# A graph kernel's histogram part: four wide row buffers, the bias add on VectorE, power and shift a step over

## The chip, the cores and the metric

The kernel runs on one NeuronCore of one Trainium2 chip. Its engines are TensorE (PE; its weight loads are shown apart as PEld), VectorE (DVE), ScalarE (ACT), GpSimd (POOL) and SyncE (SP), which here only issues DMAs. Each engine takes its own instructions in order and waits on semaphores for the others. The metric is the time of one execution on the device, in microseconds; lower is better.

## The reference

Four graph layers run one after the other on 50,000 nodes of 128 features with 12,500 edges, each followed by a layer norm of `x + layer(x)`:

```python
x = _layernorm(x + _L0_gnn_ref(x, edge_index, edge_attr_128, ...))   # an MLP on edges, mean per node, an MLP on nodes
x = _layernorm(x + _L1_gnn_ref(x, edge_index, L1_gnn_W))             # normalised sum over neighbours
x = _layernorm(x + _L2_gnn_ref(x, edge_index, edge_type_8, ...))     # two rounds with a GRU cell
x = _layernorm(x + _L3_gnn_ref(x, edge_index, ...))                  # sorted neighbours, batch norm, twice
```

The part that matters here is the first layer. For a node that no edge ends at, the aggregate is zero, so its new row is

```python
out = jax.nn.elu(concat([x, 0]) @ W2a + b2a) @ W2b + b2b
x1  = _layernorm(x + out)
```

The kernel computes this for all nodes densely ("dense groups" of 512 nodes) and mends the few nodes with edges later. Beside it, it has to order the edges by node, since the edge list comes unordered at one of its ends, and has to bring the features of each edge's source together with the edge's own attributes.

## The kernel before, in words

The change lies in one block of the program, from about 41 us to about 900 us of the profile. The block ends with a barrier for all engines. One list, `plan` (L574 to L591), sets the order of the work for every engine: `follow` walks it, and each engine runs its own function of each entry's name.

- 25 entries `hist`: VectorE makes one-hot rows of the edges' keys (L873, L874), and TensorE adds them up to a histogram of edges per node (L746). Beside that, POOL fetches the source rows of 512 edges with four indirect DMAs (`fetch`, L683), SP loads the edges' attributes into the other half of the same buffer (`load_attr`, L614) and stores both as rows of 256 values to `pair_tab` (`store_pair`, L622). This is a "wide row", and there are two buffers, `pair[0]` and `pair[1]`. `fetch` and `load_attr` of group g wait until the store of group g-2 has landed.
- one entry `table`: VectorE turns the histogram into a table of positions (L883 to L922), SP stores it to `node_tab` (L609), and POOL reads it for each edge with indirect DMAs (`note`, L691). Two dense entries follow it.
- 108 entries `rank`: the edges get their rank, in which VectorE, ScalarE and TensorE take part, and POOL reads the table (`note`, L694) and writes each edge's record to its place (`place`, L701). Four of these entries, or slots, belong to one group of edges; a slot has two notes and two placements on POOL.
- 104 entries `dense`, number k = 0 to 103, spread among the others: one behind every second `hist` (k = 0 to 11), two behind the table (12 and 13), and 90 between the 108 ranks.

A dense group g passes through the dense steps k = g to g+6, and this staggering is what the diff edits. SP loads x at k = g. TensorE's first product and ScalarE's exponential stand at k = g, VectorE's ELU (L1014) at g+2, TensorE's second product (L798) at g+3. At g+4 VectorE adds x (`residual1`), takes mean and variance (`stats1`) and adds epsilon (`eps`, L1010). POOL raises it to the power -1/2 at g+5 (`power`, L728), VectorE makes the shift from it, also at g+5 and as the last thing of its step (`shift`, L985), ScalarE then scales (`scale1`, L822), and SP stores at g+6.

For groups below `POOL_BIAS`, which is 11, POOL adds the output bias to x ahead of that (`add_bias`, L722, at k = g+3), and VectorE adds this sum to TensorE's result (L992). For the groups from 11 on VectorE adds x (L995) and then the bias (L1000) itself. SP's load of x for group g goes into one of three buffers, so it waits for the instruction that read x of group g-3: for the first groups this is POOL's bias add, later VectorE's residual add.

Of the kernel before, what the change touches and what calls it, by code (L numbers as in the profile page):

```python
# [167 lines left out]
def build(nc, a, out):  # L168
    ctx = ExitStack()
    with ctx:  # L170
# [123 lines left out]

        sets = [[sem(f"even{n}") for n in range(60)], [sem(f"odd{n}") for n in range(60)]]
# [66 lines left out]
        with nc.Block() as block:  # L362
# [142 lines left out]
         hidd, reld, elud, xbd, y1d, r1d, st1d, epsd, powd, shd, x1d) = ph.sems(31)  # L505
# [3 lines left out]
        attr_in, pair_out = ph.sems(2), ph.sems(2)  # L509
        noted, stored, fetched = gat_a, sca_a, gat_b  # L510
# [6 lines left out]
        def landed_tiles(g):  # L517

            return 16 * sum(len(pair_tiles(n)) for n in range(g % 2, g + 1, 2))
# [5 lines left out]
        def attr_landed(g):  # L525

            return 16 * sum(len(attr_parts(n)) for n in range(g % 2, g + 1, 2))
# [55 lines left out]
        POOL_BIAS = taken - 3  # L583
# [19 lines left out]
        with nc.Block() as block:  # L603

            @block.sync
            def _(sp):
# [7 lines left out]
                def load_attr(g):  # L614
                    if g >= 2:
                        sp.wait_ge(pair_out[g % 2], attr_landed(g - 2))
                    for a0, a1, n in attr_parts(g):
                        at = g * GR + a0 * P
                        sp.dma_start(pair[g % 2][0:n, a0:a1, D:2 * D],
                                     a["edge_attr"][at:at + (a1 - a0) * n, :].rearrange("(j p) d -> p j d", p=n)).then_inc(attr_in[g % 2], 16)  # L620

                def store_pair(g):  # L622
                    landed(sp, fetched[g % 2], landed_tiles(g))
                    sp.wait_ge(attr_in[g % 2], attr_landed(g))
                    for a0, a1, n in attr_parts(g):
                        at = g * GR + a0 * P
                        sp.dma_start(pair_tab[at:at + (a1 - a0) * n, :].rearrange("(j p) d -> p j d", p=n),
                                     pair[g % 2][0:n, a0:a1, :]).then_inc(pair_out[g % 2], 16)
# [12 lines left out]
                def load_x(g):  # L641
                    if g - 3 < POOL_BIAS:
                        after(sp, xbd, g - 3)
                    else:
                        after(sp, added, g - 3 - POOL_BIAS)
# [21 lines left out]
                for g in range(PAIRS - 2, PAIRS):  # L667
                    sp.wait_ge(pair_out[g % 2], attr_landed(g))
# [8 lines left out]
            def _(pool):  # L677
# [5 lines left out]
                def fetch(g):  # L683
                    if g >= 2:
                        pool.wait_ge(pair_out[g % 2], attr_landed(g - 2))
                    for j, n in pair_tiles(g):
                        t = g * J + j
                        nc.gpsimd.indirect_dma_start(pair[g % 2][0:n, j, 0:D], None, a["x"],
# [340 lines left out]
        for u in range(2):  # L1029
            fetched[u].end(landed_tiles(PAIRS - 1 - (PAIRS - 1 - u) % 2))  # L1030
# [2285 lines left out]
```

## Time and profile before

| | before |
|---|---|
| three runs, median | 4159.62 us |
| lowest and highest | 4153.79 and 4160.36 us |
| the profiled execution's own time | 4162.3 us |
| its span | 4160.5 us |
| mean granted TensorE clock | 0.937 of full |
| busy in the span: PE, DVE, ACT, POOL | 82%, 77%, 58%, 65% |

A row of the timeline tells when an instruction started, how long it was busy, and in brackets how long its engine had stood idle before it and which instruction ended that wait. A name such as `pair<-in_x,ix` is output, arrow, inputs, with buffer numbers left out. Idle time put down to "issue" is time in which the engine waited for nothing that the profile shows. SPq is SP's queue of DMAs: a row there is the issue of a transfer, not the transfer.

### The profile page before, as it was taken

How to read it: one execution, taken by the hardware profiler on the slowest of the kernel's cores; microseconds unless marked ns; L12 is line 12 of the kernel's file. 1: busy time of each engine (PE TensorE's matmuls, PEld its weight loads, DVE VectorE, ACT ScalarE, POOL GpSimd, SP SyncE). 2: the span in 40 equal slices, each digit the busy share in tenths (PEclk: the TensorE clock that was granted, in tenths of full speed). 3: DMA queues.
4: the chain of work that ended last, by engine and by line, in shares of the span. 5: the costliest groups of instructions: out<-in, count | busy, mean ns of one | idle time of the engine just before them, and what ended most of it. 6: DMA issues, size and time to landing. Idle time of an engine off the chain costs nothing. (4 is left out here: it accounts for less than half of the span.)

```text
span 4160.5 us, 56092 instructions
## 1 busy us (share of the span) xinstructions
PE 3395.2 (82%) x14893; PEld 2118.8 (51%) x14893; DVE 3210.2 (77%) x7606; ACT 2415.7 (58%) x4976; POOL 2692.4 (65%) x2442
## 2 busy tenths in 40 slices
PE   4678888858996664999889999997799589587984
PEld 3456666635665554444445555554344378464431
DVE  4668888867997886556559999999688599696874
ACT  1279898855775886233367777776133266223852
POOL 4768888857653554777558787787477543462556
PEclk9889999979998997999999999999899799898997
DMA  5645545445554776445333443433344288694983
GB/s 158 210 126 150 142 142 150 143 132 133 142 137 127 245 246 192 119 140 151 117 102 127 132 128 128 134 127 112 107 132 138 85 256 272 135 196 134 304 256 105
DMA packets 491272, 646.11 MB, mean 155 GB/s; under 512 B 73139, under 2 KB 246802, under 8 KB 490960
## 3 DMA queue, kind: packets, MB, share of 16 engines
q1 hardware_dynamic: 429520, 552.32, 42.5%
q0 software_dynamic: 55744, 89.67, 10.0%
q8 instruction: 124, 2.03, 0.2%
q14 instruction: 188, 1.54, 0.1%
q10 hardware_dynamic: 5696, 0.55, 0.1%
HBM read 414.68 MB, written 231.26 MB: 155 GB/s over the span
## 5 line engine op out<-in xcount | busy, mean ns | idle before, releaser
L1254 PE MATMUL ps<-big,Whh 128*128 128x512 f32 x1176 | 536.8, 593 | 0.9 <-ACT big L1459 0.5
L1674 PE MATMUL ps<-big,We 128*128 128x512 f32 x800 | 353.7, 595 | 6.3 <-DVE big L1824 4.8
L1254 PEld LDWEIGHTS ps<-big,Whh 128*128 128x128 f32 x1176 | 212.3, 190 | 214.5 <-issue 211.7
L791 PE MATMUL ps<-agg,W2a 128*128 128x512 f32 x392 | 214.0, 661 | 95.7 <-ACT hid L815 67.9
L1287 POOL TENSOR_TENSOR big<-big 128x512 f32<-128x512 f32 x196 | 245.6, 1275 | 70.3 <-ACT big L1281 70.3
L701 POOL DMA_INDIRECT meta<-me,rank_ix x196 | 232.3, 1185 | 60.5 <-issue 54.4
L1824 DVE SCALAR_TENSOR_TENSOR big<-r2N,zN 128x512 f32<-128x512 f32 x400 | 254.5, 689 | 10.0 <-ACT zN L1735 4.9
L694 POOL DMA_INDIRECT me<-node_tab,ix x198 | 205.5, 1038 | 69.5 <-issue 43.6
L1674 PEld LDWEIGHTS ps<-big,We 128*128 128x128 f32 x800 | 150.5, 191 | 189.0 <-issue 182.1
L1297 POOL TENSOR_TENSOR big<-big 128x512 f32<-128x512 f32 x98 | 141.5, 1464 | 160.9 <-DVE big L1292 160.9
L1272 DVE SCALAR_TENSOR_TENSOR big<-ps,bhh,hid 128x512 f32<-128x512 f32 x196 | 146.2, 746 | 104.5 <-ACT hid L1265 100.8
L1264 ACT ACTIVATE hid<-ps,brz 128x512 f32<-128x512 f32 x196 | 134.7, 687 | 135.0 <-PE ps L1254 129.7
L347 DVE BATCH_NORM_STATS2 stats<-rN 128x6 f32<-128x256 f32 x542 | 200.7, 420 | 4.8
L1763 ACT ACTIVATE win<-hid 128x512 f32<-128x512 f32 x50 | 31.5, 630 | 293.7 <-DVE hid L1842 293.7
L1204 DVE TENSOR_SCALAR zN<-rN,stats,rstd 128x128 f32<-128x128 f32 x392 | 200.2, 571 | 1.3 <-POOL rstd L1196 1.3
L822 ACT ACTIVATE yN<-rN,shq,rsq 128x128 f32<-128x128 f32 x264 | 108.5, 481 | 146.9 <-DVE shq L985 146.8
L2762 PEld LDWEIGHTS ps<-big,hid 128*128 128x128 f32 x1600 | 187.8, 195 | 6.5
L2762 PE MATMUL ps<-big,hid 128*128 128x128 f32 x1600 | 189.7, 278 | 0.0
L779 PE MATMUL ps<-big,hotrow 128*128 128x256 f32 x784 | 180.4, 383 | 10.7 <-ACT hotrow L837 10.6
L2358 POOL DMA_INDIRECT xN<-x_tab,ix x100 | 94.7, 947 | 136.9 <-DVE yN L2489 61.3
L2721 POOL DMA_INDIRECT xN<-x_tab,ix x100 | 97.8, 978 | 116.9 <-PE ps L2744 83.1
L779 PEld LDWEIGHTS ps<-big,hotrow 128*128 128x128 f32 x784 | 148.2, 192 | 47.2 <-ACT hotrow L837 18.1
(436 smaller groups left out, 10487.2 us busy)
## 6 DMA issues: line engine op xcount, KB each, us to landing
xN<-x_tab SPq DMA_DIRECT2D x196, 256.0 KB, 3.5
h_tab<-yN SPq DMA_DIRECT2D x124, 256.0 KB, 2.4
krow<-key_row SPq DMA_DIRECT2D x100, 256.5 KB, 4.5
agg<-in_xt SPq DMA_DIRECT2D x98, 256.0 KB, 3.4
big<-x_tab SPq DMA_DIRECT2D x98, 256.0 KB, 4.2
x_tab<-hid SPq DMA_DIRECT2D x98, 256.0 KB, 2.8
agg<-x_tab SPq DMA_DIRECT2D x98, 256.0 KB, 2.9
x_tab<-zN SPq DMA_DIRECT2D x98, 256.0 KB, 2.1
```

Of the source, the lines that this page charges most:

```text
L347: last = nc.vector.bn_stats(st[:, j:j + 2, :].rearrange("p r s -> p (r s)"), rows[:, j * D:(j + 2) * D].rearrange("p (r d) -> p d r", r=2))
L694: nc.gpsimd.indirect_dma_start(me[:, t, f:f + 4], None, node_tab, at_index(which, i, j)).then_inc((done or noted[i % 2]).sem, 16)
L701: nc.gpsimd.indirect_dma_start(meta[k], bass.IndirectOffsetOnAxis(ap=rank_ix[:, k, t:t + 1], axis=0), me[:, t, :], None).then_inc(stored[k ...
L779: last = nc.tensor.matmul(LOOK[j // 2][:, (j % 2) * LO:(j % 2 + 1) * LO], hotrow[k][:, h, j * P:(j + 1) * P], R[:, k, h, :], start=(h == 0 ...
L791: nc.tensor.matmul(HB[h][:, :], W2a[:, 0, h * P:(h + 1) * P], xt[g % 4], start=True, stop=True).then_inc(hidd, 1)
L1204: last = nc.vector.tensor_scalar(self.y[u][:, j, :], self.r[u][:, j, :], self.st[u][:, j, 1:2], self.rs[u][:, j, :], SUB, MUL)
L1254: last = nc.tensor.matmul(bank[:, :], Whh[:, l, c * D:(c + 1) * D], h, start=True, stop=not both)
L1272: nc.vector.scalar_tensor_tensor(self.n[u], A[u][:, :], bhh[:, self.l, 2:3], self.rz[u][:, 0, :], ADD, MUL).then_inc(first, 1)
L1287: nc.gpsimd.tensor_tensor(self.d[u], h[u], self.n[u], SUB).then_inc(self.dd, 1)
L1674: last = nc.tensor.matmul(MS[:, :], We[:, l * NTYPE + t, :], masked[g % 2][:, t, :], start=(t == 0), stop=(t == NTYPE - 1))
L1824: last = nc.vector.scalar_tensor_tensor(masked[u][:, t, :], types[u], float(t), hs[u], EQ, MUL)
L2762: last = nc.tensor.matmul(OUT[u][:, spans[j]], ranked[u][m][:, spans[j]], weightI[l][m], start=(m == 0), stop=(m == TOP - 1))
```

## The change

Three edits in the same block.

1. `wide` has four buffers for wide rows: `pair[0]`, `pair[1]` and two views of `hid_d`, tiles of the same size that stand unused in this block. Fetch and attribute load of group g now wait for the store of group g-4. The fetches of the four buffers count on four semaphores.
2. POOL's `add_bias` and the limit `POOL_BIAS` are gone. VectorE adds x and bias itself for all 98 groups, and the load of x waits for VectorE's residual add in all of them.
3. `power` stands at k = g+4 instead of g+5, the same step in which VectorE makes the variance. VectorE's `shift` keeps its step k = g+5 but moves from the end of the step to its beginning.

```diff
+        fetch_s = [gat_b[0], gat_b[1], sca_b[1], Swdge(sem("fetch"))]
...
-        attr_in, pair_out = ph.sems(2), ph.sems(2)
-        noted, stored, fetched = gat_a, sca_a, gat_b
+        attr_in, pair_out = ph.sems(4), ph.sems(4)
+        wide = [*pair, *(t[:, :, :].rearrange("p c (j d) -> p (c j) d", j=2) for t in hid4)]
+        noted, stored, fetched = gat_a, sca_a, fetch_s
...
         def landed_tiles(g):
-            return 16 * sum(len(pair_tiles(n)) for n in range(g % 2, g + 1, 2))
+            return 16 * sum(len(pair_tiles(n)) for n in range(g % 4, g + 1, 4))
...
         def attr_landed(g):
-            return 16 * sum(len(attr_parts(n)) for n in range(g % 2, g + 1, 2))
+            return 16 * sum(len(attr_parts(n)) for n in range(g % 4, g + 1, 4))
...
-        POOL_BIAS = taken - 3
...
                 def load_attr(g):
-                    if g >= 2:
-                        sp.wait_ge(pair_out[g % 2], attr_landed(g - 2))
+                    if g >= 4:
+                        sp.wait_ge(pair_out[g % 4], attr_landed(g - 4))
...
                 def load_x(g):
-                    if g - 3 < POOL_BIAS:
-                        after(sp, xbd, g - 3)
-                    else:
-                        after(sp, added, g - 3 - POOL_BIAS)
+                    after(sp, added, g - 3)
...
                 def fetch(g):
-                    if g >= 2:
-                        pool.wait_ge(pair_out[g % 2], attr_landed(g - 2))
+                    if g >= 4:
+                        pool.wait_ge(pair_out[g % 4], attr_landed(g - 4))
                     for j, n in pair_tiles(g):
                         t = g * J + j
-                        nc.gpsimd.indirect_dma_start(pair[g % 2][0:n, j, 0:D], None, a["x"],
-                                                     bass.IndirectOffsetOnAxis(ap=ix[0:n, IX_SRC, t:t + 1], axis=0)).then_inc(fetched[g % 2].sem, 16)
+                        nc.gpsimd.indirect_dma_start(wide[g % 4][0:n, j, 0:D], None, a["x"],
+                                                     bass.IndirectOffsetOnAxis(ap=ix[0:n, IX_SRC, t:t + 1], axis=0)).then_inc(fetched[g % 4].sem, 16)
...
-                def add_bias(g):
-                    after_ring(pool, x_in, g, 16)
-                    after(pool, r1d, g - 2)
-                    nc.gpsimd.tensor_tensor(flat(xb[g % 2]), flat(xd[g % 3]), flat(b2b_less), ADD).then_inc(xbd, 1)
-
...
                 def dense(k):
-                    staged(k - 3, POOL_BIAS, add_bias)
-                    staged(k - 5, NG, power)
+                    staged(k - 4, NG, power)
...
                 def residual1(g):
                     after(dve, y1d, g)
                     after(dve, x1d, g - 2)
-                    if g < POOL_BIAS:
-                        after(dve, xbd, g)
-                        nc.vector.tensor_tensor(flat(r1[g % 2]), OUT0[g % 2][:, :], flat(xb[g % 2]), ADD).then_inc(r1d, 1)
-                    else:
-                        after_ring(dve, x_in, g, 16)
-                        nc.vector.tensor_tensor(flat(r1[g % 2]), OUT0[g % 2][:, :], flat(xd[g % 3]), ADD).then_inc(added, 1)
+                    after_ring(dve, x_in, g, 16)
+                    nc.vector.tensor_tensor(flat(r1[g % 2]), OUT0[g % 2][:, :], flat(xd[g % 3]), ADD).then_inc(added, 1)
...
                 def bias1(g):
-                    if g >= POOL_BIAS:
-                        after(dve, added, g - POOL_BIAS)
-                        nc.vector.tensor_tensor(flat(r1[g % 2]), flat(r1[g % 2]), flat(b2b_less), ADD).then_inc(r1d, 1)
+                    after(dve, added, g)
+                    nc.vector.tensor_tensor(flat(r1[g % 2]), flat(r1[g % 2]), flat(b2b_less), ADD).then_inc(r1d, 1)
...
                 def dense(k):
+                    staged(k - 5, NG, shift)
                     staged(k - 4, NG, residual1)
                     staged(k - 2, NG, elu)
                     staged(k - 4, NG, bias1)
                     staged(k - 4, NG, stats1)
                     staged(k - 4, NG, eps)
-                    staged(k - 5, NG, shift)
```

What this does to the engines' order shows at three places. On POOL, around the last two dense steps ahead of the table and the two behind it, before (fetches into `pair`, `rsq` is the power, `xb` the bias add, `me` the notes):

```order
L722 TENSOR_TENSOR xb<-xN,b2b_less 128x512
L728 TENSOR_TENSOR rsq<-veq,mhalf 128x4
L688 DMA pair<-in_x,ix 128x128 x8
L722 TENSOR_TENSOR xb<-spare_x,b2b_less 128x512
L728 TENSOR_TENSOR rsq<-veq,mhalf 128x4
L688 DMA pair<-in_x,ix 128x128
L688 DMA pair<-in_x,ix 84x128
L694 DMA me<-node_tab,ix 128x4 x10
L722 TENSOR_TENSOR xb<-xN,b2b_less 128x512
L728 TENSOR_TENSOR rsq<-veq,mhalf 128x4
L722 TENSOR_TENSOR xb<-xN,b2b_less 128x512
L728 TENSOR_TENSOR rsq<-veq,mhalf 128x4
```

and now:

```order
L722 TENSOR_TENSOR rsq<-veq,mhalf 128x4
L687 DMA hid_d<-in_x,ix 128x128 x8
L722 TENSOR_TENSOR rsq<-veq,mhalf 128x4
L687 DMA pair<-in_x,ix 128x128
L687 DMA pair<-in_x,ix 84x128
L693 DMA me<-node_tab,ix 128x4 x10
L722 TENSOR_TENSOR rsq<-veq,mhalf 128x4 x2
L693 DMA me<-node_tab,ix 128x4 x2
```

The bias adds are gone, each power stands one dense step further up, and behind the ten notes stand two powers in a row.

On VectorE, in one slot of the rank part, before (`hid<-hid` is the ELU, `shq` the shift, `big<-iota_lo,ef` the rank's one-hot rows):

```order
L874 TENSOR_SCALAR big<-iota_lo,ef 128x256 x4
L995 TENSOR_TENSOR rN<-ps,xN 128x512
L1014 SCALAR_TENSOR_TENSOR hid<-hid 128x1024
L1000 TENSOR_TENSOR rN<-rN,b2b_less 128x512
L347 BN_STATS stats<-rN 128x6 x2
L1010 TENSOR_SCALAR veq<-stats 128x4
L985 SCALAR_TENSOR_TENSOR shq<-stats,rsq 128x4
L874 TENSOR_SCALAR big<-iota_lo,ef 128x256 x4
```

and now:

```order
L867 TENSOR_SCALAR big<-iota_lo,ef 128x256 x4
L978 SCALAR_TENSOR_TENSOR shq<-stats,rsq 128x4
L984 TENSOR_TENSOR rN<-ps,xN 128x512
L1002 SCALAR_TENSOR_TENSOR hid<-hid 128x1024
L988 TENSOR_TENSOR rN<-rN,b2b_less 128x512
L349 BN_STATS stats<-rN 128x6 x2
L998 TENSOR_SCALAR veq<-stats 128x4
L867 TENSOR_SCALAR big<-iota_lo,ef 128x256 x4
```

The same instructions; the shift stands ahead of the residual add instead of behind `veq`, the variance.

On SP, ahead of the node table's store (the first row is the load of x for dense step 11; `odd23` counts POOL's bias adds, `odd35` VectorE's residual adds), before:

```order
L649 DMA spare_x<-in_x 128x512 [waits odd23]
L653 DMA agg<-in_xt 128x512 [waits odd20]
L657 DMA x_tab<-xN 128x512 [waits odd30]
L627 DMA pair_tab<-pair 128x4x256 [waits odd52,gather_b1]
L619 DMA pair<-in_edge_attr 128x128 [waits odd53]
L619 DMA pair<-in_edge_attr 84x128
L627 DMA pair_tab<-pair 128x256 [waits odd51,gather_b0]
L627 DMA pair_tab<-pair 84x256
L612 DMA node_tab<-big 128x2x1024 [waits odd7]
```

and now:

```order
L648 DMA spare_x<-in_x 128x512 [waits odd35]
L652 DMA agg<-in_xt 128x512 [waits odd20]
L656 DMA x_tab<-xN 128x512 [waits odd29]
L629 DMA pair_tab<-hid_d 128x4x256 [waits odd53,fetch]
L621 DMA pair<-in_edge_attr 128x128 [waits odd54]
L621 DMA pair<-in_edge_attr 84x128
L629 DMA pair_tab<-pair 128x256 [waits odd50,gather_b0]
L629 DMA pair_tab<-pair 84x256
L614 DMA node_tab<-big 128x2x1024 [waits odd7]
```

The order is the same. The first row now waits for VectorE's residual add of group 8, which VectorE has in dense step 12, behind its part of the table.

## Rows read from the trace of the kernel before

**Rows 1.** Busy by stretch: length; PE, PEld, DVE, ACT, POOL busy; clock, DMA, GB/s.
```profile
94.00:200.00 106.00, 65.27 (x372) 42.75 (x372) 69.53 (x279) 25.90 (x54) 86.47 (x81) 0.82 0.72 218
...
500.00:600.00 100.00, 82.49 (x442) 61.37 (x440) 82.18 (x269) 88.19 (x162) 82.22 (x75) 0.98 0.48 140
```

**Rows 2.** POOL's waits, 41 to 240 us: total us, times, longest.
```profile
POOL me L694 <- DMA node_tab<-big: 18.3, 1, 18.3
POOL pair L688 <- DMA pair_tab<-pair: 12.5, 10, 4.0
```

**Rows 3.** Timeline of POOL: start, us, engine, line, op, count, idle before.
```profile
42.14 1.15 POOL L688 DMA_INDIRECT pair<-in_x,ix  x1 [0.17 <-issue]
...
104.28 1.28 POOL L722 TENSOR_TENSOR xb<-xN,b2b_less 128x512 f32<-128x512 f32 x1
...
117.29 1.06 POOL L728 TENSOR_TENSOR rsq<-veq,mhalf 128x4 f32<-128x4 f32 x1
...
196.46 1.03 POOL L728 TENSOR_TENSOR rsq<-veq,mhalf 128x4 f32<-128x4 f32 x1
```

**Rows 4.** Timeline of VectorE (DVE), 93 to 239 us.
```profile
93.91 0.69 DVE L992 TENSOR_TENSOR rN<-ps,xb 128x512 f32<-128x512 f32 x1 [14.90 <-POOL xb L722]
...
131.77 0.16 DVE L985 SCALAR_TENSOR_TENSOR shq<-stats,rsq 128x4 f32<-128x4 f32 x1 [3.53 <-POOL rsq L728]
...
138.42 0.68 DVE L992 TENSOR_TENSOR rN<-ps,xb 128x512 f32<-128x512 f32 x1
...
197.53 0.16 DVE L985 SCALAR_TENSOR_TENSOR shq<-stats,rsq 128x4 f32<-128x4 f32 x1 [3.52 <-POOL rsq L728]
...
200.08 0.42 DVE L886 COPY big<-ps 128x256 f32<-128x256 f32 x1 [0.70 <-PE ps L746]
...
238.40 0.17 DVE L1010 TENSOR_SCALAR veq<-stats 128x4 f32<-128x4 f32 x1
```

**Rows 5.** Timeline of SP's queue, 196 to 215 us.
```profile
196.54 0.35 SPq L649 DMA_DIRECT2D spare_x<-in_x  x1
...
198.36 0.70 SPq L619 DMA_DIRECT2D pair<-in_edge_attr  x1
...
203.05 0.80 SPq L627 DMA_DIRECT2D pair_tab<-pair  x2
...
214.07 0.38 SPq L612 DMA_DIRECT2D node_tab<-big  x1
```

**Rows 6.** Timeline of POOL, 218 to 236 us.
```profile
218.35 0.98 POOL L694 DMA_INDIRECT me<-node_tab,ix  x1 [18.34 <-DMA node_tab<-big]
...
230.57 1.27 POOL L722 TENSOR_TENSOR xb<-xN,b2b_less 128x512 f32<-128x512 f32 x1
...
235.24 1.02 POOL L694 DMA_INDIRECT me<-node_tab,ix  x1 [0.19 <-issue]
```

**Rows 7.** POOL's waits, 240 to 860 us.
```profile
POOL rsq L728 <- DVE shq L985: 14.3, 3, 7.6
```

**Rows 8.** Groups on POOL, 240 to 850 us: count, busy, mean ns, idle before.
```profile
L701 POOL DMA_INDIRECT meta<-me,rank_ix x175 | 207.2, 1184 | 53.1 <-issue 49.2 <-ACT yN L822 2.7 <-ACT xN L822 1.2
L694 POOL DMA_INDIRECT me<-node_tab,ix x186 | 193.1, 1038 | 47.9 <-issue 40.3 <-DMA me<-node_tab,ix 3.7 <-DVE rank_ix L970 3.7
```

**Rows 9.** Timeline of POOL at 515 us.
```profile
515.79 1.42 POOL L701 DMA_INDIRECT meta<-me,rank_ix  x1 [0.30 <-issue]
```

**Rows 10.** Timeline of VectorE, 513 to 536 us.
```profile
513.94 0.69 DVE L995 TENSOR_TENSOR rN<-ps,xN 128x512 f32<-128x512 f32 x1
...
515.67 0.69 DVE L1000 TENSOR_TENSOR rN<-rN,b2b_less 128x512 f32<-128x512 f32 x1
...
517.19 0.17 DVE L1010 TENSOR_SCALAR veq<-stats 128x4 f32<-128x4 f32 x1
...
532.07 0.42 DVE L954 SCALAR_TENSOR_TENSOR F_bc<-ps,big 128x256 f32<-128x256 f32 x1
...
535.95 0.68 DVE L995 TENSOR_TENSOR rN<-ps,xN 128x512 f32<-128x512 f32 x1
```

More of the change, by code:

```diff
@@ L504, in build @@
         (hoth, histd, cum, tot, off, offs, start_, tabs, own_d, has_d, map_d, hot, hotT, looked, counted, based, eqd, radd, base_w, ranked,
-         hidd, reld, elud, xbd, y1d, r1d, st1d, epsd, powd, shd, x1d) = ph.sems(31)
+         hidd, reld, elud, y1d, r1d, st1d, epsd, powd, shd, x1d) = ph.sems(30)
         tab_st, mv_set, squared, squared_hi, hot_hi, added, filled, pads_out = ph.sems(8)
@@ L614, in load_attr @@
                 def load_attr(g):
-                    if g >= 2:
-                        sp.wait_ge(pair_out[g % 2], attr_landed(g - 2))
+                    if g >= 4:
+                        sp.wait_ge(pair_out[g % 4], attr_landed(g - 4))
                     for a0, a1, n in attr_parts(g):
                         at = g * GR + a0 * P
-                        sp.dma_start(pair[g % 2][0:n, a0:a1, D:2 * D],
-                                     a["edge_attr"][at:at + (a1 - a0) * n, :].rearrange("(j p) d -> p j d", p=n)).then_inc(attr_in[g % 2], 16)
+                        sp.dma_start(wide[g % 4][0:n, a0:a1, D:2 * D],
+                                     a["edge_attr"][at:at + (a1 - a0) * n, :].rearrange("(j p) d -> p j d", p=n)).then_inc(attr_in[g % 4], 16)
                 def store_pair(g):
-                    landed(sp, fetched[g % 2], landed_tiles(g))
-                    sp.wait_ge(attr_in[g % 2], attr_landed(g))
+                    landed(sp, fetched[g % 4], landed_tiles(g))
+                    sp.wait_ge(attr_in[g % 4], attr_landed(g))
                     for a0, a1, n in attr_parts(g):
@@ L627, in store_pair @@
                         sp.dma_start(pair_tab[at:at + (a1 - a0) * n, :].rearrange("(j p) d -> p j d", p=n),
-                                     pair[g % 2][0:n, a0:a1, :]).then_inc(pair_out[g % 2], 16)
+                                     wide[g % 4][0:n, a0:a1, :]).then_inc(pair_out[g % 4], 16)
                 def hist(i):
@@ L666, in _ @@
                 follow(hist=hist, table=table, dense=dense, rank=lambda at: quarters(at, first=((0, rows),)))
-                for g in range(PAIRS - 2, PAIRS):
-                    sp.wait_ge(pair_out[g % 2], attr_landed(g))
+                for g in range(PAIRS - 4, PAIRS):
+                    sp.wait_ge(pair_out[g % 4], attr_landed(g))
                 sp.wait_ge(filled, 1)
@@ L1028, in build @@
         noted_pad.end(32)
-        for u in range(2):
-            fetched[u].end(landed_tiles(PAIRS - 1 - (PAIRS - 1 - u) % 2))
+        for u in range(4):
+            fetched[u].end(landed_tiles(PAIRS - 1 - (PAIRS - 1 - u) % 4))
         for s in stored:
```

## The prediction, made before the changed kernel ran

> **What bounds the kernel now.** I read the stretches first, to see whether the part that the diff touches is limited by an engine. It runs from 41 us to about 900 us and is closed by a barrier, so what it gains or loses is passed on whole. In its second half (the rank part) POOL is busy 82 us of every 100 and in its first half (the histogram part) 86 of 106 [rows 1]. That is less than full only because POOL pauses some 0.3 us between two indirect DMAs: idle time that is put down to issue, 49.2 us ahead of 175 placements [rows 8]. With these pauses POOL is full in both halves; no other engine is. POOL's other waits are what a change can win: 12.5 us for buffers `pair` to be stored, 18.3 us for the node table [rows 2], and 14.3 us for VectorE just behind it [rows 7].
>
> Then the timeline of POOL in the histogram part [rows 3]. A dense step there is eight fetches, one bias add (1.28 us) and one power (1.04 us). Power 0 starts at 117.29 and power 6 at 196.46: six steps of 13.2 us. VectorE does its share of a step in less: it waits 14.90 us for the first bias and 3.53 us for the power in each later step [rows 4]. So POOL sets the pace up to the table, which VectorE starts at 200.08 [rows 4]; the store of the node table, SP's next entry, follows at 214.07 [rows 5], and POOL's first note 4.3 us after that [rows 6].
>
> **The change part by part, to the table.** Terms are against the profiled execution: 4162.3 us, 1.8 us more than its span of 4160.5.
>
> Four wide buffers: the ten waits of 12.5 us would have been pauses of 0.3 anyway, so 9.5 us go, 9.0 of them ahead of step 4. Nothing takes their place: pair g waits for the store of pair g-4, four pairs of 5 us earlier, while the stored data stayed away at most 4.0 us beyond the two-buffer limit.
>
> Bias adds off POOL: eleven of about 1.23 us from start to start; eight lie ahead of the table.
>
> Power a step earlier: power 0 now stands behind 40 fetches instead of 48. From the first fetch (42.14) to the second bias (104.28) are 62.1 us; less 9.0 of stalls and 1.2 for the first bias, power 0 starts at 94.0. VectorE waits for no POOL result before, so it has group 0's variance by about 83.
>
> Period: 13.2 less 1.23 for the bias, less 0.4 for the shorter lockout explained below: 11.6 us. VectorE needs 6.6 for two histogram steps (131.85 to 138.42, [rows 4]) and 3.4 for the dense step (513.94 to 517.36, [rows 10]), 10.0 with nothing to wait for; it stays covered. The eleven new adds on VectorE (0.69 each, [rows 10]) cost nothing there for that reason; without POOL's cover they would cost 7.6 us.
>
> Power 6 then starts at 94.0 + 6 x 11.6 = 163.6. VectorE's last dense step ahead of the table now needs only this one, and needs it at its head: 1.07 us to see it, 3.4 of dense work, and the 2.4 us from shift to table (197.69 to 200.08, [rows 4]) put the table at 170.5 instead of 200.08. That is 29.5 us, of which about 9 are stalls, 10 biases and lockout, and the rest the power and shift that no longer stand ahead of it.
>
> **What the change adds: a wait on SP.** The load of x for step 11 used to wait for POOL's bias add (196.54, ahead of the table). Now it waits for VectorE's residual add of the *next* dense step, which VectorE does behind the table. Behind this load on SP stand the loads and store of the step (1.8 us), the last attribute loads with their landing (198.36 to 203.05, 4.7 us), the last pair stores (0.8) and then the node table, all in [rows 5]. With 0.8 us for shift and residual it leaves 8.0 us after the table is ready, instead of 0.1. POOL waits for it and so does all that follows. First note: 218.35 - 29.5 + 7.9 = 196.8.
>
> Ten notes take 12.2 us (218.35 to 230.57) with power 8 right behind, without the two biases [rows 6]: power 8 at 209.0, VectorE's variance 9 at 209.0 + 1.07 + 3.4 = 213.5. Before it was at 238.57 [rows 4]: VectorE is 25 us ahead. POOL starts the rank part's first note at 214.7 instead of 235.24 [rows 6], 20.5 ahead, with one power (1.2) already behind it. POOL then had 14.3 us of waits for VectorE [rows 7], so its own limit there is 36 us of gain. VectorE's 25 decides, and I take 2 off, because POOL's power now waits for VectorE in the same step and VectorE for POOL's previous one: **23 us** at the first placements. Bounds 18 (POOL's lead alone, less 2) and 30 (the table's 29.5).
>
> **The rank part.** Its number of POOL instructions is the same and POOL had no wait of size in it. What can change is the lockout. The plain length of an indirect DMA is about 0.98 us, but placements take 1.184 and notes 1.038 on average, over 175 and 186 of them [rows 8]: 36 + 11 = 47 us, with some 9 more on the powers. The row of 515.79 shows how: a placement that starts 0.12 us into VectorE's bias add takes 1.42 us [rows 9, 10], until that add ends and then its plain length. Most of it is from the 1.22 us ELU step `hid<-hid`.
>
> The order moves the ELU. Where POOL leads, VectorE now sees the power 1.07 us after its start and goes at once into residual and ELU, so the ELU occupies 1.75 to 2.95 us after the power's start. POOL's DMAs start at 1.2 and 2.55 after it: one is held 0.3 to 0.4 us a step instead of 0.65 on average. Over the some 80 steps that would be up to 22 us. Where VectorE is late nothing changes: a slot with 3.9 us of rank work (532.07 to 535.95, [rows 10]) and 3.4 of dense work stands against POOL's 6.9, two notes, two placements, four pauses and a power [rows 8]. I take half, **10 us**, with ends of +22 and, if each ELU is met at its beginning by a DMA (1.1 a step), -35.
>
> The Trainium skill ("SBUF — State Buffer", section "Who interferes with whom") says that the shared port pair is an exclusive lock and infers that `tensor_tensor` does not hold up descriptor generation. By it the moved biases would cost POOL's fetches nothing. The trace differs: 0.44 us in the row of 515.79. The measurement decides; the price is small, at most 11 x 0.5 = 5 us, and the period of 11.6 has room for 0.1 a step of it.
>
> **Sum.** 23 + 10 = 33 us: 4162.3 - 33 = 4129.3. The three runs have a median of 4159.62, 2.7 below the profile; half of that off gives 4128.
>
> **The rivals.**
> 1. Only the front gain. The lockout stays at its 56 us or rises a little, since ELU and DMAs have nearly the same period as before. For it: half of the slots are those in which VectorE is late. Against: the shift's place fixes the ELU behind the power. 23, down to 10 us with 13 more lockout: 4137 to 4150, middle 4139.
> 2. The alignment holds in nearly every step: 23 + 22 = 45 and a little from the tail, 4115. Against: VectorE's late slots.
> 3. Slower. In the slots with 3.9 us of rank work on VectorE its dense step ends 7.3 us after the last one, and POOL's power of the same step, which before took an older variance, must wait, since POOL gets there after 6.9. Of 108 slots 27 are such: at 0.4 that is 11 us; at 1.1, if part of the power's answer (1.07) comes into the loop too, 30. With 30 lost and 23 gained it ends at 4169. It decides from 23/27 = 0.85 us a slot. Against: one slot in six has no dense step and gives POOL's queue and VectorE time to part again, and VectorE's other slots are shorter than POOL's.
> 4. Not what it says: the front gain is given back where another engine turns out to pace the rank part (ScalarE is busy 88 of 100, [rows 1]). Then 0 to 8 us: 4156. Against: ScalarE's time is no limit until 12% are gone.
>
> **How the numbers follow.** Forecast (gain of 26 to 40) 0.50; rival 1 0.25; rival 2 0.12; rival 3 0.06; rival 4 0.04; the rest, a front gain that falls short of 18, 0.03. The time of a likely case is uncertain by 4 us from table and ports alone. For 8 in 10 I go from 4113 (rival 2) to 4149 (the far end of rival 1). A measurement here can tell about 0.2%, 8.3 us, from no change. Faster by more: forecast, rivals 1 and 2 and part of the rest, 0.89; within: 0.05; slower: 0.06.
>
> **What would show it.** Right: no wait `pair_tab<-pair` on POOL; powers 11.6 us apart up to the table; the table starts near 170; the node table's store stands about 8 us behind the last table instruction; first note near 197; POOL's placements below 1.184 on average. Wrong: powers in the rank part that wait for `veq` (rival 3), a mean of placements and notes as before (rival 1), or a VectorE that waits for ScalarE's or TensorE's results in the rank part (rival 4).

## The result, and the profile after

| | before | after |
|---|---|---|
| median of four runs | 4158.82 us | 4127.53 us |
| lowest and highest | 4153.79 and 4160.36 | 4123.79 and 4128.74 |
| profiled execution, span | 4162.3, 4160.5 | 4127.35, 4125.6 |
| granted TensorE clock | 0.937 | 0.935 |

The ratio is 0.9923, with a 95% interval of 0.9907 to 0.9938: 31.3 us faster. The prediction was 4128.0 us, in a range of 4113 to 4149.

Line numbers moved: fetch is L687 now, note L693, place L700, power L722, shift L978, residual L984, bias L988, variance L998, ELU L1002.

POOL's timeline after, with the same columns as [rows 3, 6]: start, duration, engine, line, operation, count, idle time before it.

```profile
94.66 1.05 POOL L722 TENSOR_TENSOR rsq<-veq,mhalf 128x4 f32<-128x4 f32 x1
...
106.29 1.04 POOL L722 TENSOR_TENSOR rsq<-veq,mhalf 128x4 f32<-128x4 f32 x1
...
196.60 0.98 POOL L693 DMA_INDIRECT me<-node_tab,ix  x1 [16.55 <-DMA node_tab<-big]
...
208.95 1.04 POOL L722 TENSOR_TENSOR rsq<-veq,mhalf 128x4 f32<-128x4 f32 x1
213.64 1.01 POOL L722 TENSOR_TENSOR rsq<-veq,mhalf 128x4 f32<-128x4 f32 x1 [3.65 <-DVE veq L998]
214.82 1.02 POOL L693 DMA_INDIRECT me<-node_tab,ix  x1 [0.17 <-issue]
...
263.34 1.56 POOL L700 DMA_INDIRECT meta<-me,rank_ix  x1 [0.30 <-issue]
...
859.67 0.97 POOL L700 DMA_INDIRECT meta<-me,rank_ix  x1 [0.30 <-issue]
```

The powers start at 94.66 and 106.29 (117.29 and 130.69 before), the first note at 196.60 instead of 218.35 [rows 6], the rank part's first note at 214.82 instead of 235.24, the first placement at 263.34 instead of 285.65 and the last one at 859.67 instead of 897.18. So 22.3 us were gained up to the first placement and 15.2 in the rank part. The next block begins 37.5 us earlier; the very last stages give 2 to 3 us of that back.

VectorE's timeline after, beside [rows 4]:

```profile
165.03 0.16 DVE L978 SCALAR_TENSOR_TENSOR shq<-stats,rsq 128x4 f32<-128x4 f32 x1 [0.94 <-POOL rsq L722]
...
170.83 0.42 DVE L879 COPY big<-ps 128x256 f32<-128x256 f32 x1 [0.71 <-PE ps L739]
...
183.77 1.06 DVE L915 SCALAR_TENSOR_TENSOR big<-spare_win,big 128x512 f32<-128x512 f32 x1
...
184.74 0.68 DVE L984 TENSOR_TENSOR rN<-ps,spare_x 128x512 f32<-128x512 f32 x1
...
210.02 0.16 DVE L978 SCALAR_TENSOR_TENSOR shq<-stats,rsq 128x4 f32<-128x4 f32 x1 [21.87 <-POOL rsq L722]
...
213.39 0.17 DVE L998 TENSOR_SCALAR veq<-stats 128x4 f32<-128x4 f32 x1
```

The table starts at 170.83 instead of 200.08. Behind it VectorE stands idle for 21.87 us, as the next power is queued on POOL behind ten notes, and these behind the node table. The queue of SP shows why the node table is late, beside [rows 5]:

```profile
185.44 0.34 SPq L648 DMA_DIRECT2D spare_x<-in_x  x1
...
187.26 1.81 SPq L621 DMA_DIRECT2D pair<-in_edge_attr  x2
191.45 0.80 SPq L629 DMA_DIRECT2D pair_tab<-pair  x2
192.29 0.38 SPq L614 DMA_DIRECT2D node_tab<-big  x1
```

The last instruction of the table starts at 183.77, and the store of the table is issued at 192.29: the load of x at 185.44 waited for the residual add of 184.74, and all else stands behind it. The groups on POOL, 240 to 850 us, beside [rows 8]:

```profile
L700 POOL DMA_INDIRECT meta<-me,rank_ix x190 | 201.4, 1060 | 57.2 <-issue 55.9 <-DVE shq L978 0.7 <-DVE rank_ix L963 0.6
L693 POOL DMA_INDIRECT me<-node_tab,ix x178 | 195.2, 1096 | 46.1 <-issue 41.1 <-DMA me<-node_tab,ix 3.7 <-DVE rank_ix L963 0.6
L722 POOL TENSOR_TENSOR rsq<-veq,mhalf 128x4 f32<-128x4 f32 x82 | 90.3, 1102 | 22.2 <-DVE veq L998 20.5
```

A placement takes 1.060 us instead of 1.184; a note takes more, 1.096 instead of 1.038. POOL's waits for VectorE in this stretch are 20.5 us for the variance, where the kernel before has 14.3 for the shift [rows 7]. None of them lies between 260 and 814 us. 11.4 us stand ahead of the first placement and 9.1 in the last slots from 814 us on; the kernel before waits as long for VectorE in its last slots (9.2 us from 854 us on), but behind the end of this stretch.

### The profile page after: what moved, and what is told of

Its sections match the earlier page's. It is cut to its first block and busy times, and to the rows that moved or that the text cites. A ratio compares the mean times of both kernels' runs of the same rounds, so it can differ in the third digit from the quotient of the medians.

```text
span 4125.6 us, 56084 instructions
## 1 busy us (share of the span) xinstructions
PE 3396.9 (82%) x14893; PEld 2135.4 (52%) x14893; DVE 3209.0 (78%) x7617; ACT 2414.6 (59%) x4976; POOL 2661.0 (65%) x2431
## 5 line engine op out<-in xcount | busy, mean ns | idle before, releaser
L693 POOL DMA_INDIRECT me<-node_tab,ix x198 | 215.9, 1091 | 67.9 <-issue 46.1
L700 POOL DMA_INDIRECT meta<-me,rank_ix x196 | 207.4, 1058 | 58.7 <-issue 57.0
L784 PE MATMUL ps<-agg,W2a 128*128 128x512 f32 x392 | 198.5, 631 | 12.0 <-DMA agg<-in_xt 9.7
L791 PE MATMUL ps<-W2b,hid 128*128 128x128 f32 x1056 | 145.3, 297 | 46.6 <-DVE rN L988 46.6
L2346 POOL DMA_INDIRECT xN<-x_tab,ix x100 | 94.8, 948 | 136.4 <-DVE yN L2477 60.7
L791 PEld LDWEIGHTS ps<-W2b,hid 128*128 128x128 f32 x1056 | 140.6, 210 | 65.9 <-DVE hid L1002 60.3
```

What stands on the lines that cost most here:

```text
L693: nc.gpsimd.indirect_dma_start(me[:, t, f:f + 4], None, node_tab, at_index(which, i, j)).then_inc((done or noted[i % 2]).sem, 16)
L700: nc.gpsimd.indirect_dma_start(meta[k], bass.IndirectOffsetOnAxis(ap=rank_ix[:, k, t:t + 1], axis=0), me[:, t, :], None).then_inc(stored[k ...
L784: nc.tensor.matmul(HB[h][:, :], W2a[:, 0, h * P:(h + 1) * P], xt[g % 4], start=True, stop=True).then_inc(hidd, 1)
L791: last = nc.tensor.matmul(OUT0[g % 2][:, spans[j]], hid1[g % 3][:, c, spans[j]], W2b[:, c, :], start=(c == 0), stop=(c == 1))
```

## The experiments

The profiles start the first fetch at slightly different times (38.9 to 42.1 us), so I measure two lengths in each: **front**, from POOL's first fetch to its first placement, and **rank**, from the first placement to the last. "Sum" is front and rank against before (855.0 us); "time" is the median against the median of before on the same chip. Medians of before there were 4159.79 (first group of runs), 4163.47 (second) and 4161.76 (third), so a time that an expectation below names is to be read as a difference.

| kernel | front | rank | placement, mean | sum | time | ratio, 95% |
|---|---|---|---|---|---|---|
| before | 243.5 | 611.5 | 1.185 | | | |
| after | 221.3 | 596.3 | 1.058 | -37.4 | -31.3 | 0.9923 (0.9907 to 0.9938) |
| e_wide | 234.0 | 612.3 | 1.189 | -8.7 | -7.7 | 0.9986 (0.9978 to 0.9995) |
| e_bias | 287.0 | 610.6 | 1.188 | +42.5 | +45.8 | 1.0116 (1.0101 to 1.0131) |
| e_wide_bias | 231.0 | 610.8 | 1.190 | -13.3 | -12.9 | 0.9972 (0.9960 to 0.9984) |
| e_power | 232.7 | 599.3 | 1.071 | -23.1 | -23.6 | 0.9946 (0.9933 to 0.9959) |
| e_two | 239.5 | 597.3 | 1.062 | -18.3 | -17.3 | 0.9960 (0.9946 to 0.9973) |
| e_pool_bias | 225.0 | 596.6 | 1.057 | -33.5 | -35.3 | 0.9921 (0.9907 to 0.9935) |
| e_sp_first | 212.7 | 598.5 | 1.058 | -43.8 | -41.0 | 0.9901 (0.9886 to 0.9917) |
| e_both_first | 209.7 | 598.9 | 1.069 | -46.5 | -42.7 | 0.9895 (0.9879 to 0.9911) |
| e_one_first | 208.4 | 598.0 | 1.072 | -48.7 | -49.2 | 0.9882 (0.9867 to 0.9897) |
| e_shift_end | 221.8 | 613.9 | 1.135 | -19.4 | -16.9 | 0.9959 (0.9946 to 0.9973) |
| e_elu_last | 218.3 | 632.4 | 1.300 | -4.3 | -2.2 | 0.9995 (0.9986 to 1.0004) |
| e_elu_psum | 216.2 | 581.1 | 1.037 | -57.7 | -57.9 | 0.9857 (0.9842 to 0.9872) |

Sum and time agree within some 6 us in every row: what is gained or lost between first fetch and last placement comes through to the end.

### One part of the change alone

**Four buffers**, `pair[g % 2]` to `wide[g % 4]` and nothing else.

> The kernel before with one part of the change: the wide rows go through four buffers instead of two. Theory: POOL's ten waits of 12.5 us for stored buffers go, less 0.3 us of pause each, and as POOL paces the part up to the node table the first placement comes 9 us earlier (276.6 instead of 285.65) and the run ends at 4148 to 4151. Rival A (the stalls were slack that another engine needed anyway): 4157 to 4160. Rival B (more than the stalls, since the steps fall differently against VectorE): 4140 to 4146.

The front is 9.5 us shorter and the rank part the same: the stalls were on the path, at the price of the sum's first term. In time the kernel is 7.7 us shorter, a little less than the 8.6 to 11.6 us that the expectation comes to.

**Bias on VectorE**, two buffers:

```diff
 def load_x(g):          # SP
-    if g - 3 < POOL_BIAS: after(sp, xbd, g - 3)
-    else: after(sp, added, g - 3 - POOL_BIAS)
+    after(sp, added, g - 3)
 def dense(k):           # POOL
-    staged(k - 3, POOL_BIAS, add_bias)
```

> The kernel before with one part of the change: VectorE adds the bias in every dense group and POOL in none, two wide buffers and the old places of power and shift. Theory: slower. The load of x on SyncE now waits for VectorE's residual add of a later dense step, the pair stores stand behind this load, and with two buffers POOL's fetches wait for the pair stores: some 4 to 9 us in each of the eight steps up to the table against 1.2 us saved on each bias. First placement 20 to 45 us later than 285.65; the run ends at 4180 to 4220. Rival (POOL is only relieved of eleven adds): 4146 to 4150.

It makes the kernel slower by 46 us. SP's queue, then POOL's timeline of this run show how:

```profile
139.90 0.34 SPq L646 DMA_DIRECT2D xN<-in_x  x1
...
141.28 0.38 SPq L627 DMA_DIRECT2D pair_tab<-pair  x1
```

```profile
136.22 0.98 POOL L685 DMA_INDIRECT pair<-in_x,ix  x1 [0.30 <-issue]
146.17 0.94 POOL L685 DMA_INDIRECT pair<-in_x,ix  x1 [8.97 <-DMA pair_tab<-pair]
```

The load of x at 139.90 waited for VectorE's residual add (139.19 in this run), the pair store stands behind it, and with two buffers POOL stands still for 8.97 us until that store has landed. Over the part this wait grows from 12.5 us [rows 2] to

```profile
POOL pair L685 <- DMA pair_tab<-pair: 66.3, 13, 9.8
```

**Four buffers and bias.**

> The kernel before with two parts of the change, four wide buffers and the bias in VectorE, power and shift in their old places. Theory (the bias alone cost 43 us up to the first placement, because fetches waited for pair stores that stand behind the load of x; with four buffers they have 25 us for it): the first placement stands 230 to 240 us behind the first fetch (before 243.5, buffers alone 234.0, bias alone 286.9), rank part as before at 610 to 613 us, and the run ends at 4140 to 4153. Rival (the late load of x holds the pace by itself): 4165 to 4190.

The same bias move, worth -43 us in the front with two buffers, is worth +3.0 with four (234.0 to 231.0). The pair stores still stand behind the load of x, but POOL has no wait for them in this run. What stays is the late node table: here POOL waits 25.7 us for it.

**Power and shift**, two buffers, bias on POOL:

```diff
 def dense(k):           # POOL
-    staged(k - 5, NG, power)
+    staged(k - 4, NG, power)
 def dense(k):           # VectorE
+    staged(k - 5, NG, shift)
     staged(k - 4, NG, residual1)
 ...
     staged(k - 4, NG, eps)
-    staged(k - 5, NG, shift)
```

> The kernel before with one part of the change: POOL's power and VectorE's shift stand one dense step earlier, VectorE's shift at the head of its step; two buffers, biases on POOL. Theory: power 6 instead of power 7 is the last that VectorE needs ahead of the table, so the first placement comes about 10 us earlier, and the rank part, in which this kernel does the same as the changed one, is 10 to 15 us shorter by the lockout: 4133 to 4140. Rival (the rank part's gain needs the bias on VectorE): rank part as before, 4147 to 4150.

10.8 us in the front and 12.2 in the rank part, 23 in all. This part alone brings most of the change, and 12.2 of the 15.2 us that the rank part gains; the rival falls.

### One part taken out of the change

> The changed kernel with the two wide buffers of before instead of four: bias on VectorE, power and shift in the new places. Theory (the wide rows' buffers are what makes the rest affordable): pair stores stand on SyncE behind the load of x, which now waits for a residual add on VectorE; with two buffers POOL's fetches wait for these stores. As power comes early, the wait is shorter than with the old order, but 1 to 2 us a step come back beside the 9.5 us of before: 11 to 25 us slower than the changed kernel, 4139 to 4152. Rival (only the 9.5 us of stalls return): 4135 to 4138.

Going back to two buffers costs 18.2 us of front, twice the stalls of the kernel before; `pair_tab` waits come to 25.3 us. The rival (9.5) falls.

> The changed kernel with the bias adds of the first eleven groups back on POOL: four buffers, power and shift in the new places. Theory: POOL has 1.2 us more in each of eight steps up to the table (about 10 us), but the load of x no longer waits for VectorE behind the table, so the node table's store follows the table at once (8 us earlier relative to it): the two nearly cancel, first placement within -2 to +6 us of 263.3, and the run ends at 4126 to 4133. Rival (the biases' time is lost and the store's wait was hidden): 4136 to 4140.

Putting the bias back on POOL costs 3.7 us of front, and no difference to the changed kernel can be measured. The powers stand 12.8 us apart instead of 11.6, but the node table's store no longer waits: POOL's idle time for the table is 7.6 us instead of 16.6. The two cancel, as expected.

So the parts don't add. Alone their fronts are -9.5, +43.4 and -10.8, a loss of 23.1; together they gain 22.2.

### The new wait on SP

`e_sp_first` takes the load of x for dense step 11, which stood ahead of the node table's store on SP, and issues it right behind that store:

```diff
 def table(_):           # SP
     ...node table's store...
+    load_x(HELD)        # HELD is dense step 11
 def dense(k):
-    staged(k, NG, load_x)
+    if k != HELD:
+        staged(k, NG, load_x)
```

> The changed kernel with one edit: SyncE issues the node table's store before the load of x for dense step 11, which there waits from 171 to 185.44 us for VectorE's residual add behind the table. Theory (this wait stands on the path: POOL waits 16.6 us for the node table, and all that follows waits for POOL): the store goes out about 7 us earlier, at 185, POOL's first note starts near 189 instead of 196.6, the first placement 6 to 8 us earlier than 263.3, and the run ends at 4120 to 4122. Rival A (VectorE decides the first placements, since it has waited 21.9 us for POOL's power and catches up late): the first placement moves by less than 2 us, 4126 to 4129. Rival B (the load of x for step 11, now later, is itself late for the residual add that needs it): a new wait of VectorE on x, and no gain.

SP's queue in this run:

```profile
182.52 0.37 SPq L615 DMA_DIRECT2D node_tab<-big  x1
...
183.11 0.34 SPq L650 DMA_DIRECT2D spare_x<-in_x  x1
```

```profile
187.37 0.98 POOL L696 DMA_INDIRECT me<-node_tab,ix  x1 [9.66 <-DMA node_tab<-big]
```

POOL waits 9.66 us for the table instead of 16.55, and the front is 8.6 us shorter: the price that the prediction put on this wait (7.9) was on the path to the full. Both rivals fall. That x comes late is no harm, since the residual add that needs it is steps away.

VectorE's 21.87 us of idle time were the next question. `e_both_first` moves two powers ahead of the ten notes and of POOL's wait for the node table, `e_one_first` one:

```diff
+        POWER_FIRST = (taken - 2, taken - 1)    # e_one_first: (taken - 2,)
 def table(_):           # POOL
+    for k in POWER_FIRST: power(k - 4)         # the staged call leaves these out
     pool.wait_ge(tab_st, 16)
     for j in range(J): note(0, j)
```

> As the run with the node table's store first on SyncE, and besides it POOL does its powers 8 and 9 ahead of the ten first notes instead of behind each of the two dense steps after them. Theory: power 8 then needs nothing from the table and starts during POOL's wait for the node table, VectorE's idle time of 21.9 us between its residual add (184.74) and its shift (210.02) shrinks to a few us, the rank part's first note starts 5 to 6 us earlier again, near 201 to 203, and the run ends 13 to 20 us below the changed kernel: 4108 to 4115. Rival: POOL, which is full from the first note on, gains only what the two waits for a variance (3.65 and 0.86 us) and the node table cost it: 4118 to 4121. Second rival: power 9 waits for a variance that VectorE makes only behind the table, holds the notes up by it, and the gain is zero or a loss (4127 to 4132).

> The run with the node table's store first on SyncE, and only power 8 ahead of POOL's ten first notes, power 9 behind them. Theory: power 8 finds its variance ready near 187, while POOL waits for the node table anyway, and power 9 no longer waits 3.65 us for its variance as it does where both stand ahead or both behind: the first placement comes 2 to 4 us earlier after POOL's first fetch than the 212.7 us (both behind) and 0 to 2 us earlier than the 209.7 us (both ahead): 4111 to 4118. Rival (what POOL gains there it waits for again at the next powers, since VectorE's step of about 4.7 us sets the pace until the placements begin): first placement as with both ahead, no difference that can be measured to 4117.

POOL with both ahead, then with one:

```profile
187.85 1.04 POOL L728 TENSOR_TENSOR rsq<-veq,mhalf 128x4 f32<-128x4 f32 x1 [8.18 <-DVE veq L1005]
192.53 1.01 POOL L728 TENSOR_TENSOR rsq<-veq,mhalf 128x4 f32<-128x4 f32 x1 [3.65 <-DVE veq L1005]
193.72 1.06 POOL L697 DMA_INDIRECT me<-node_tab,ix  x1 [0.17 <-issue]
```

```profile
186.31 1.04 POOL L728 TENSOR_TENSOR rsq<-veq,mhalf 128x4 f32<-128x4 f32 x1 [8.21 <-DVE veq L1005]
187.78 1.06 POOL L697 DMA_INDIRECT me<-node_tab,ix  x1 [0.44 <-DVE shq L985]
...
200.23 1.05 POOL L728 TENSOR_TENSOR rsq<-veq,mhalf 128x4 f32<-128x4 f32 x1
201.47 1.02 POOL L697 DMA_INDIRECT me<-node_tab,ix  x1 [0.19 <-issue]
```

With both ahead my theory missed (13 to 20 us expected, 12 in the front): the variance for power 8 is made only behind the table, so power 8 waits 8.18 us, and power 9 then holds the notes up by 3.65 us more. With one ahead the power ends as the table lands, the notes start at once, and power 9 finds its variance ready. The fronts are 212.7, 209.7 and 208.4. In time these three can't be told from each other, but `e_one_first` beats the changed kernel beyond its intervals (0.9882 against 0.9923) and is the best of the kernels here that compute the whole output. VectorE's longest idle time, 21.87 us, is 14.97 in `e_sp_first` and 1.16 + 9.61 in `e_one_first`; the last step makes it 4.2 us less and the front 4.3 shorter. What is left of it is the time of the ten notes.

### What makes the rank part shorter

> The changed kernel with VectorE's shift put back to the end of its dense step, nothing else. Theory of the lockout (the shift at the head puts ELU behind POOL's power, so that POOL's indirect DMAs start in it less often): up to the first placement no loss, even 3 us of gain, since VectorE no longer needs the power at its step's head; but in the rank part placements go back from 1.058 us on average towards 1.18, the part is 10 to 15 us longer, and the run ends at 4134 to 4142. Rival (the shorter placements come from something else, such as the bias add on VectorE, which moves ELU as well): placements stay at 1.05 to 1.08 and the run ends at 4122 to 4130. Second rival (the order costs VectorE the table): the table starts later, as the power of the step before is no longer enough, and the run ends over 4140.

The shift's place alone undoes the gain of the rank part: 613.9 us against 596.3, a little more than the 10 to 15 us expected, and placements of 1.135 us. The bias has no part in it, since it stays on VectorE here and since `e_pool_bias` keeps the gain without it. The front of this run was to be 3 us shorter and is 0.5 longer, as fetches too are held: the powers up to the table stand 12.2 us apart instead of 11.6.

That it is ELU and its access needs another run: the same kernel, in which ELU reads its second operand from PSUM. It leaves ELU's positive part out of the output, so it is a probe and no candidate.

```diff
-scalar_tensor_tensor(hid1, hid1, 1.0, above, MIN, ADD)
+scalar_tensor_tensor(hid1, hid1, 1.0, OUT0[g % 2] over both halves, MIN, is_lt)   # from g = 2 on
```

> The changed kernel with shift at the end of VectorE's step (the run before of that order had a rank part of 613.9 us from the first to the last placement), and in it ELU's instruction reads its second operand from the PSUM bank of the output of layer 0 instead of from SBUF, and compares instead of adding, from the third group on: this leaves ELU's positive part out of the output. All else is the same in number, size and order. Theory (an instruction of VectorE with both tensors in SBUF holds POOL's DMA starts and powers until it ends; one with an operand in PSUM does not): the 73 starts that fall into ELU, which cost 44 us beyond their plain length in that run, take 0.97 us (DMA) or 1.04 us (power); placements average 1.00 to 1.04 us instead of 1.135, and the rank part shrinks to 585 to 600 us. Rival (the long placements come from the order of the work, not from ELU's access): placements stay at 1.12 to 1.15 and the rank part at 611 to 616.

The rank part falls by 32.8 us, to 581.1, a little below the 585 to 600 expected. ELU (VectorE) and a placement (POOL) that starts 0.06 us into it:

```profile
314.07 1.20 DVE L1002 SCALAR_TENSOR_TENSOR hid<-hid,ps 128x1024 f32<-128x1024 f32 x1
```

```profile
314.13 0.99 POOL L700 DMA_INDIRECT meta<-me,rank_ix  x1 [0.31 <-issue]
```

And the opposite, ELU at the end of VectorE's step, on top of `e_sp_first`:

```diff
     staged(k - 4, NG, residual1)
-    staged(k - 2, NG, elu)
     staged(k - 4, NG, bias1)
     staged(k - 4, NG, stats1)
     staged(k - 4, NG, eps)
+    staged(k - 2, NG, elu)
```

> The run with the node table's store first on SyncE, with ELU moved behind the variance at the end of VectorE's dense step (shift, residual, bias, statistics, variance, ELU). Theory of the lockout: ELU then occupies 3.6 to 4.85 us after the power's start instead of 1.75 to 2.95, and POOL's third and fourth DMA of a step start near 3.9 and 5.2: one start a step is held by 0.9 us instead of 0.35, about +0.5 us in 54 of the steps, against which POOL gets its variance 1.2 us earlier, in 15 steps with 28 us of waits: placements average 1.10 to 1.18, rank part 598 to 620 us, run 4119 to 4140. Rival (the earlier variance is worth more than the lockout): 4105 to 4116.

The direction was right and the size far too small: the rank part is 33.9 us longer, and one moved instruction gives back the whole gain of the change. ELU and a note that starts 0.27 us into it:

```profile
407.53 1.22 DVE L1005 SCALAR_TENSOR_TENSOR hid<-hid 128x1024 f32<-128x1024 f32 x1
```

```profile
407.80 1.79 POOL L696 DMA_INDIRECT me<-node_tab,ix  x1 [0.30 <-issue]
```

The note takes until ELU ends (408.75) and then 0.84 us more, its plain 0.97 us less about 0.1. From the first placement to the last every one of these kernels has the same 366 indirect DMAs and 81 powers on POOL. Set against VectorE's work at the moment of its start, each DMA's time beyond 0.97 us and each power's beyond 1.04 us give this ("in ELU" counts from 0.01 us ahead of ELU's start to its end):

| | before | after | e_shift_end | e_elu_last | e_elu_psum |
|---|---|---|---|---|---|
| DMAs that start in ELU | 54, 31.7 us | 59, 21.1 us | 59, 36.5 us | 73, 57.5 us | 40, 1.5 us |
| held in all, DMAs and powers | 60.7 us | 44.6 us | 63.6 us | 86.0 us | 25.4 us |
| rank part | 611.5 us | 596.3 us | 613.9 us | 632.4 us | 581.1 us |

So the change doesn't keep DMAs out of ELU: there are more starts in it than before. It lets them fall into its last part: 53 of the 59 starts lie in ELU's second half (25 of 54 before), and each costs 0.36 us instead of 0.59. In `e_elu_last` it is 0.79. The powers are held by 5.1 us instead of 8.8; before, 8.3 of that was in ELU, and after none. The matches of the edges' keys (`big<-xT,ef,mask` on VectorE) hold DMAs for 3.7 us instead of 8.1. The bias add holds them for 8.2 us after, in 19 starts of 0.43 us, against 5.5 before. In all 16.1 us less is held, against the 15.2 by which the rank part is shorter.

How this comes about shows in two dense steps of the changed kernel, VectorE and then POOL. In the first VectorE has waited for the power, in the second it has not.

```profile
523.19 0.16 DVE L978 SCALAR_TENSOR_TENSOR shq<-stats,rsq 128x4 f32<-128x4 f32 x1 [4.67 <-POOL rsq L722]
523.90 1.22 DVE L1002 SCALAR_TENSOR_TENSOR hid_c<-hid_c 128x1024 f32<-128x1024 f32 x1
...
531.18 1.22 DVE L1002 SCALAR_TENSOR_TENSOR hid<-hid 128x1024 f32<-128x1024 f32 x1
532.32 0.68 DVE L988 TENSOR_TENSOR rN<-rN,b2b_less 128x512 f32<-128x512 f32 x1
```

```profile
522.11 1.04 POOL L722 TENSOR_TENSOR rsq<-veq,mhalf 128x4 f32<-128x4 f32 x1
...
524.67 1.28 POOL L693 DMA_INDIRECT me<-node_tab,ix  x1 [0.30 <-issue]
...
531.14 0.98 POOL L693 DMA_INDIRECT me<-node_tab,ix  x1 [0.30 <-issue]
532.43 1.45 POOL L700 DMA_INDIRECT meta<-me,rank_ix  x1 [0.30 <-issue]
```

78 ELUs begin in the rank part. In 43 of their steps VectorE waited for the power ahead of its shift. There ELU stands where the prediction put it, and in every one of them exactly one DMA starts, 0.76 to 0.79 us into ELU, and is held by some 0.32 us. In the 35 other steps ELU comes later behind the power, and still only 15 DMAs start in ELU, for 6.6 us. In 18 of these steps one starts up to 0.1 us ahead of ELU, as at 531.14, and takes its plain time; in 17 of them the next one then meets the bias add, as at 532.43.

## Why the prediction came out, point by point

- **POOL paces both halves.** Right, with the stretch behind the table left to VectorE, as the prediction had it: from 213 to 260 us POOL waits 20.9 us for the variance. All gains and losses of the table above are read on POOL's timeline, and they reach the end.
- **Stalls, -9.5 us.** 9.5 us in `e_wide`.
- **Power 0 at 94.0, period 11.6, table at 170.5.** 94.66, 11.55 and 170.83. The 0.4 us a step that were put down to the shorter lockout are 0.6 (`e_shift_end`, 12.2). Nine bias adds stood ahead of the table before, not eight; the sum uses seven of them, so this changes nothing.
- **The wait on SP: table's store 8.0 us behind the table, first note 196.8.** 192.29 against 183.77 + 1.06, which is 7.5, and 196.60. `e_sp_first` priced it at 8.6 us.
- **23 us at the first placement.** 22.3. Power 8 stood at 208.95 (209.0), variance 9 ended at 213.56 (213.5), the rank part began at 214.82 (214.7).
- **The rank part, 10 us.** This is the step that was mis-sized: 15.2 us. The price of a held DMA after the move (0.3 to 0.4) was right, 0.32, and so was the share of the steps in which the power fixes ELU's place, 43 of 78. What failed is "Where VectorE is late nothing changes", by which the old 0.65 us would stay in the other half. The 35 steps of that half cost 0.19 us each in ELU. `e_shift_end` shows that all of the gain hangs on the shift's place. ELU's share of what is held, DMAs and powers together, fell by 18.9 us (40.0 to 21.1) and the matches' share on DMAs by 4.4. Against that powers met matches (4.7 us, almost nothing before), and the bias add took 2.7 more, in groups that had it on VectorE before too.
- **The sum.** 33 us were predicted between first fetch and last placement, and 37.4 came. That the time still fell on the forecast is partly luck: some 5 us more in the rank part stand against 2 to 3 us lost in the last stages and a profile of before that was 3.5 us above its median.
- **Rival 1** (no gain in the rank part) is what `e_shift_end` makes. **Rival 2** (22 us there) was nearer than rival 1 in size, but not in its reason: the alignment that it needs in nearly every step held in 43 of 78. **Rival 3** fell: it needs a wait for the variance in 27 slots of the rank part, and between 260 and 814 us POOL has not one. The 9.1 us of such waits in the last slots are what POOL waited for VectorE there before too (9.2). **Rival 4** fell: TensorE does wait for VectorE's bias add now, 60.4 us in 22 waits between 240 and 860, but all its waits there are 81.4 us against 88.7, and POOL stays as full as before, 81.89 of 100 us against 82.22 [rows 1].
- **"The moved biases cost nothing on VectorE."** Right, but what they bring was not priced apart. It is next to nothing (`e_pool_bias`), because the new wait on SP eats it. With that wait removed the same edit pays.

TensorE's waits, 240 to 860 us (total, times, longest):

```profile
PE ps L791 <- DVE rN L988: 60.4, 22, 5.2
```

And the busy times after in the same stretch of 100 us as in [rows 1]:

```profile
500.00:600.00 100.00, 86.14 (x452) 66.27 (x452) 82.81 (x275) 90.55 (x166) 81.89 (x77) 0.95 0.51 149
```

Three things stay open. Why DMAs mostly start beside ELU in the steps in which VectorE hasn't waited was not tried; the three orders that ran (1.058, 1.135, 1.300 us a placement) show only how much hangs on the order. What is held is open as well: each of these DMAs reads its row numbers from an SBUF tile (`ix`, `rank_ix`), and no run tells a hold of that read from a hold of the rest of the instruction. And the 2 to 3 us of the last stages are of the size by which runs of one kernel differ here.

## What to carry to other kernels

When work moves to another engine, follow the buffer that it releases: here the bias add was harmless in itself, but a load waited for it, and in the same queue stood everything that others were waiting for; more buffers turned a loss of 43 us into a gain of 3, and moving one queue entry brought another 8.6. When POOL issues many indirect DMAs, look at where VectorE's long instruction with two SBUF operands falls relative to them: two other orders of the same instructions cost 18 and 34 us here. Price the parts of a change apart only where their fronts don't share a queue.

## What the runs showed of the hardware

The Trainium skill ("SBUF — State Buffer", section "Who interferes with whom") says that a VectorE instruction with at most one SBUF input, outside of VectorE's modes that use two ports, does not contend with GpSimd. This case agrees: with its second operand in PSUM the same instruction of 1.2 us held nothing (40 starts, 1.5 us in all), and with both in SBUF it held 59 starts for 36.5 us. The residual add, which reads PSUM and SBUF, held its 73 starts by 0.04 us each, while the bias add, the same operation with both in SBUF, held 19 by 0.43.

The same section of the Trainium skill infers that `tensor_tensor` does not hold up descriptor generation. The runs differ, as those 19 starts are indirect DMAs, if what is held in them is that generation. The measurement decides on the price of the instruction.

What I had not expected is the size: the waits are not a fixed tax but follow the phase between two engines. With ELU behind bias, statistics and variance instead of ahead of them, its starts cost 2.7 times as much (57.5 us against 21.1).
